# A token mixer and a gated feed-forward part on 8 cores: entering products re-ordered, splits ahead of statistics, W1 products in pairs

### Which function is being tuned?

```python
h = unfold_and_weigh(x)                       # 4096 tokens of 64 channels for each of 4 images
h = concat([cls_tok, h])
h = h + s5(ln(h), fwd) + flip(s5(flip(ln(h)), bwd))   # xs = scan(Lbar, B x); gelu(C xs + D x)
xf = ln(h)
H = gelu(xf @ W1 + b1)                        # 64 -> 256
probs = softmax(H @ Wg + bg)                  # 8 experts
assign = argmax(probs)
out = sum_e where(assign == e, probs[:, e] * (H @ Wd[e] + bd[e]), 0)
h = h + out
```

### Which lines change?

In the first function, the forward entering product of the third chunk and the two end products come before the last chunk's transposes, and ScalarE swaps the product's halves before it keeps the last chunk; the other own entering products follow in the first function, and the backward token kernel is made after them, in another bank, and kept later by ScalarE. The second backward entering product goes behind the first backward leaving products. In the feed-forward part, VectorE makes three of item 0's four splits before the statistics of item 1 and the fourth after them; all tiles use split products; the W1 products alternate between partitions 0 to 63 and 64 to 127, into four banks for either item; and the work of item 1 is placed at other tiles on all engines. The diff is cut to its core.

```diff
                     if d != way:
@@ -536,6 +546,31 @@
                     nc.tensor.matmul(g.pV[OWN][:, 0:256], g.LV[:, 2 * FWD + r, :], own(g.u, OWN, r)[:, 0:256],
                                      start=(r == 0), stop=False, skip_group_check=True)
                 enter_end(nc, g, OWN).then_inc(g.entered_forward, 1)
...
+
+            def first_end():
+
+                pe.wait_ge(g.first_made, 1)
+                pe.wait_ge(g.ki_made, 1)
+                nc.tensor.matmul(g.pFirst[:, 0:1], g.carry[:, CARRY_FIRST, :], g.uC[0:F, PRE:PRE + 1], start=True, stop=False,
+                                 skip_group_check=True)
+                nc.tensor.matmul(g.pFirst[0:F, 1:2], g.KI[:, FWD, 0, 0:F], g.uC[:, PRE:PRE + 1], start=False, stop=True,
+                                 skip_group_check=True).then_inc(g.end_made, 1)
+
+            def enter_own_back():
+
+                pe.wait_ge(g.u_made, CHUNKS + 1)
+                pe.wait_ge(w1_high, 1)
+                for r in range(2):
+                    last = nc.tensor.matmul(g.pBack[0][:, 256:512], g.LV[:, 2 * BWD + r, :], own(g.u, OWN, r)[:, 256:512],
+                                            start=(r == 0), stop=(r == 1))
+                last.then_inc(g.entered_back, 1)
+
+            def enter_own_last():
+
+                for r in range(2):
+                    last = nc.tensor.matmul(g.pForward[0][:, 256:512], g.LV[:, 2 * FWD + r, :], own(g.u, OWN, r)[:, 256:512],
+                                            start=(r == 0), stop=(r == 1))
+                last.then_inc(g.entered_forward, 1)
 
             pe.wait_ge(idle_made, 1)
             keep_warm(5, CH, 0)
@@ -571,9 +606,12 @@
             enter_end(nc, g, OTHER).then_inc(g.entered_other, 1)
             token_matrices(FWD)
             turn_out(CHUNKS - 1)
+            first_end()
+            enter_own_first()
+            turn_out_last()
+            enter_own_back()
+            enter_own_last()
             token_matrices(BWD)
-            turn_out_last()
-            enter_own_first()
 
         def scalar(act):
             def moments(p):
@@ -609,7 +647,7 @@
                 nc.scalar.activation(near[:], near[:], ACT.Copy, bias=-ROUND_INT).then_inc(done, 1)
 
             def keep_kernel(d):
-                act.wait_ge(w_out, 3 + d)
+                act.wait_ge(w_out, 3)
                 nc.scalar.copy(g.KI[:, d].rearrange("p i k -> p (i k)"), pToken[d]).then_inc(g.ki_made, 1)
 
             def entering():
@@ -701,10 +739,14 @@
             keep_kernel(FWD)
             keep_u(3)
             cosines(FWD)
-            keep_kernel(BWD)
-            keep_u(4)
+            act.wait_ge(g.end_made, 1)
+            nc.scalar.copy(g.X[:, FWD, 0:1], g.pFirst[:, 0:1]).then_inc(g.end_kept, 1)
+            nc.scalar.copy(g.end_raw[:], g.pFirst[0:F, 1:2]).then_inc(g.end_kept, 1)
             act.wait_ge(g.entered_forward, 1)
             swap_halves(nc, g.turned_forward[:, 0:256], g.pV[OWN][:, 0:256]).then_inc(g.forward_turned, 1)
+            act.wait_ge(g.last_turned, 1)
+            q = slice(256 * GROUP[CHUNKS - 1], 256 * GROUP[CHUNKS - 1] + 256)
+            nc.scalar.copy(g.u[:, :, q].rearrange("p r (h k) -> p h r k", h=2), of_blocks(pU)).then_inc(g.u_made, 1)
...
-    pFirst = bank[5]
-    pO = [bank[3], bank[3], bank[7][:, 416:480]]
-
-    pH = lambda i, h: (bank[0:2] if h == 0 else bank[4:6]) if i == 0 else (bank[0:2] if h == 0 else (bank[2], bank[0]))
+    pO = [bank[2], bank[3], bank[7][:, 416:480]]
+
+    pH = lambda i, h: bank[0:2] if h == 0 else bank[4:6] if i == 0 else bank[2:4]
     pG = (bank[2], bank[1], pEndG)
...
     def nth_part(i, h, par):
 
-        return 2 * (1 - par) + h + 1 if i == 0 else END_PART + 2 * h + par + 1
+        return 2 * par + h + 1 if i == 0 else END_PART + 2 * par + h + 1
+
+    HEIGHTS = {(0, 1): 1, (0, 0): 2, (1, 0): 3, (1, 1): 4}
...
     def tensor(pe):
-        def enter_forward(i):
-
-            q = item_quads(i)
+        def enter_back_second():
+
+            q = item_quads(1)
+            pe.wait_ge(freed_back, 1)
             for r in range(2):
-                last = nc.tensor.matmul(pForward[i][:, q], g.LV[:, 2 * FWD + r, :], own(g.u, OWN, r)[:, q], start=(r == 0), stop=(r == 1))
-            last.then_inc(g.entered_forward, 1)
-
-        def enter_back(i):
-
-            q = item_quads(i)
-            if i == 0:
-                pe.wait_ge(g.ki_made, 2)
-            else:
-                pe.wait_ge(freed_back, 1)
-            for r in range(2):
-                last = nc.tensor.matmul(pBack[i][:, q], g.LV[:, 2 * BWD + r, :], own(g.u, OWN, r)[:, q], start=(r == 0), stop=(r == 1))
+                last = nc.tensor.matmul(pBack[1][:, q], g.LV[:, 2 * BWD + r, :], own(g.u, OWN, r)[:, q], start=(r == 0), stop=(r == 1))
             last.then_inc(entered_back, 1)
...
-        def hide_first(par):
-
-            r = slice(F * par, F * par + F)
-            if par == 0:
-                pe.wait_ge(u_high, 1)
+        def hide(i):
+
+            low, high = (0, F), (F, 2 * F)
+            done = 4 * i
+            pe.wait_ge(u_high, i + 1)
+            if i == 0:
                 pe.wait_ge(freed_back, 3)
+            else:
+                pe.wait_ge(activated, 4)
             for h in range(2):
+                if (i, h) == (1, 1):
+                    pe.wait_ge(based, 1)
+                    pe.wait_ge(logits_kept, 1)
                 for weight in range(2):
-                    nc.tensor.matmul(pH(0, h)[par][:], g.W1P[weight][r, 128 * h:128 * h + 128], u[0][0][r, :],
-                                     start=(weight == 0), stop=False)
-            pe.wait_ge(u_made, 1)
+                    for par, (a, b) in enumerate((low, high)):
+                        nc.tensor.matmul(pH(i, h)[par][:], g.W1P[weight][a:b, 128 * h:128 * h + 128], u[i][0][a:b, :],
+                                         start=(weight == 0), stop=False)
+                if i == 1 and h == 0:
+                    low_halves(i, h)
             for h in range(2):
-                nc.tensor.matmul(pH(0, h)[par][:], g.W1P[0][r, 128 * h:128 * h + 128], u[0][1][r, :],
+                if i == 0 or h == 1:
+                    low_halves(i, h)
+
+        def low_halves(i, h):
+
+            pe.wait_ge(u_made, i + 1)
+            for par, (a, b) in enumerate(((0, F), (F, 2 * F))):
+                nc.tensor.matmul(pH(i, h)[par][:], g.W1P[0][a:b, 128 * h:128 * h + 128], u[i][1][a:b, :],
...
-
-        def hide(h, par):
-
-            r = slice(F * par, F * par + F)
-            if (h, par) == (0, 0):
-                pe.wait_ge(u_made, 2)
-                pe.wait_ge(activated, 4)
-            if (h, par) == (1, 0):
-                pe.wait_ge(logits_kept, 1)
-            if (h, par) == (1, 1):
-                pe.wait_ge(heightened, 1)
-            for value, weight in PARTS:
-                last = nc.tensor.matmul(pH(1, h)[par][:], g.W1P[weight][r, 128 * h:128 * h + 128], u[1][value][r, :],
-                                        start=((value, weight) == PARTS[0]), stop=((value, weight) == PARTS[-1]))
-            last.then_inc(hidden, 1)
...
@@ -1201,25 +1223,20 @@
             pe.wait_ge(gate_kept, min(i, 1) + 1)
             if i == 0:
                 pe.wait_ge(g.bias_here, 16)
-                pe.wait_ge(u_made, 2)
+                pe.wait_ge(logits_kept, 1)
             if i == 1:
-                pe.wait_ge(based, 1)
+                pe.wait_ge(heightened, HEIGHTS[1, 1])
             nc.tensor.matmul(pO[i][0:P, 0:n], gT[k, 0:P], g.bias[k].rearrange("k b c -> k (b c)")[:, 0:n],
...
-        def speak_whole(t):
-            if t == 0:
-                pe.wait_ge(gelued, 7)
-            for h in range(2):
-                pe.wait_ge(activated, 2 * (t % 2) + h + 1)
-                last = nc.tensor.matmul(pE[t % NE][:], whole[:, h, t % 2, 128 * (t // 2):128 * (t // 2) + 128], g.Wd[:, h, :],
-                                        start=(h == 0), stop=(h == 1))
-            last.then_inc(spoke, 1)
-
         def speak(i, t):
             n = tile(i, t)
-            pe.wait_ge(chosen, n - NE + 1)
-            if (i, t) == (0, WHOLE_TILES):
+            if n >= NE:
+                pe.wait_ge(chosen, n - NE + 1)
+            else:
+                pe.wait_ge(gelued, 7)
+                pe.wait_ge(activated, 4)
+            if n == 0:
                 pe.wait_ge(g.wd_low, 2)
             pe.wait_ge(parted, END_PART if is_end(i) else nth_part(i, 1, t % 2))
...
-        first_end()
-        pe.wait_ge(g.u_made, 5)
-        enter_back(0)
-        enter_forward(0)
         pe.wait_ge(end_kept, 2)
+        pe.wait_ge(g.ki_made, 2)
         within(FWD, 0, True)
         within(BWD, 0, True)
         bring_h(0)
-        enter_back(1)
         leave(BWD, 0)
+        enter_back_second()
         leave(FWD, 0)
         turn_in(0, BWD)
...
         turn_out(0)
-        hide_first(0)
-        hide_first(1)
+        hide(0)
...
         turn_in(1, BWD)
         turn_logits(0)
         turn_in_end()
```

(129 more changed lines are left out.)

### What did one profiled run look like?

One profiled execution on the slowest core, in us unless ns is written; L12 is line 12 of the kernel. 1 busy time (PEld: TensorE's weight loads), 2 busy tenths in 40 slices (PEclk: granted clock), 3 DMA queues, 4 the chain that ended last, 5 costly groups with the idle time before them and its releaser, 6 DMA issues.

```text
span 121.9 us, 1799 instructions; the slowest of 8 cores (119.1 to 121.9 us)
## 1 busy us (share of the span) xinstructions
PE 104.6 (86%) x523; PEld 74.5 (61%) x523; DVE 93.5 (77%) x260; ACT 57.9 (47%) x211; POOL 53.4 (44%) x110
## 2 busy tenths in 40 slices
PE   4979999999799989939996899499999964999930
PEld 2321997989699869716874554138655833577610
DVE  1689799999999785999585438899335699949882
ACT  4623998959789867875134832022807200000000
POOL 2669899898983800000070005405000705435880
PEclk9999999999999999997699999965569999999999
DMA  2699986000000000000000000000000010010011
GB/s 30 73 258 397 323 183 216 12 0 0 0 0 5 0 0 0 3 0 0 0 0 8 0 0 0 0 0 0 0 0 0 0 43 0 0 48 0 0 46 43
DMA packets 2832, 5.14 MB, mean 42 GB/s; under 512 B 318, under 2 KB 1214, under 8 KB 2822
## 3 DMA queue, kind: packets, MB, share of 16 engines
q1 hardware_dynamic: 2822, 5.03, 14.9%
HBM read 4.50 MB, written 0.52 MB: 41 GB/s over the span
## 4 chain that ended last, share of the span: by engine, by line
PE 46%; DVE 27%; ACT 7%; DMA 7%; POOL 6%; issue 4%; SPq 1%; DVEq 0%
PE bank L1229 16%; PE bank L453 10%; DMA a_img<-in_image 7%; DVE a_prod L367 4%; DVE b_hid L1588 3%; PE bank L1169 3%; ACT a_sq L592 2%; ACT b_whole L1307 2%; DVE b_half L1654 2%; PE bank L1207 2%; PE bank L1147 2%; POOL b_guess L1752 2%; POOL b_guess L1744 1%; ACT a_sq L587 1%; PE bank L1088 1%
## 5 line engine op out<-in xcount | busy, mean ns | idle before, releaser
L1229 PE MATMUL bank<-WdP,b_hid 128*128 128x512 f32 (+1 forms) x84 | 22.4, 420 | 1.3 <-DVE b_hid L1588 1.3
L1229 PEld LDWEIGHTS bank<-WdP,b_hid 128*128 128x128 f32 (+1 forms) x84 | 15.5, 190 | 7.9 <-issue 3.1
L1643 DVE TENSOR_TENSOR b_ms<-bank,b_gate 128x512 f32<-128x512 f32 (+1 forms) x17 | 11.7, 688 | 9.6 <-PE bank L1229 9.2
L367 DVE TENSOR_TENSOR a_prod<-bank,a_odd 128x512 f32<-128x512 f32 x24 | 15.3, 678 | 0.0
L1032 POOL TENSOR_TENSOR b_quarter<-b_half 128x256 f32<-128x256 f32 (+1 forms) x8 | 6.0, 749 | 14.7 <-DVE b_half L1654 14.5
L422 PE MATMUL bank<-a_idle 128*128 128x512 f32 (+1 forms) x14 | 8.2, 727 | 1.6 <-DVE a_y L297 1.6
L1036 POOL TENSOR_TENSOR b_res<-b_eighth,b_hs 128x128 f32<-128x128 f32 (+1 forms) x8 | 4.3, 537 | 10.8 <-DVE b_hs L1660 10.3
L1742 POOL TENSOR_SCALAR b_var<-b_mv 128x8 f32<-128x8 f32 x1 | 0.2, 237 | 18.4 <-DVE b_mv L1549 18.4
L367 DVE TENSOR_TENSOR a_prod<-bank,a_even 128x512 f32<-128x512 f32 x12 | 8.2, 681 | 0.1
L1654 DVE TENSOR_TENSOR b_half<-b_ms 128x256 f32<-128x256 f32 (+1 forms) x17 | 8.1, 483 | 0.0
L453 PE MATMUL bank<-a_earlier,a_prod 128*128 128x128 f32 x48 | 7.6, 294 | 0.2 <-DVE a_prod L367 0.2
(11 more groups left out here) (298 smaller groups left out, 251.8 us busy)
## 6 DMA issues: line engine op xcount, KB each, us to landing
a_odd<-in_odd SPq DMA_DIRECT2D x4, 264.0 KB, 9.2
a_img<-in_image SPq DMA_DIRECT2D x2, 512.0 KB, 8.0
a_even<-in_even SPq DMA_DIRECT2D x4, 256.0 KB, 9.3
ffn<-in_ffn SPq DMA_DIRECT2D x1, 672.0 KB, 8.3
tokens<-b_res SPq DMA_DIRECT2D x4, 128.0 KB
a_ssm<-in_ssm SPq DMA_DIRECT2D x1, 256.0 KB, 6.9
bias<-in_bias SPq DMA_DIRECT2D x1, 144.0 KB
small<-in_small SPq DMA_DIRECT2D x1, 82.0 KB, 2.6
```

Source lines behind the costliest of these rows:

```text
L367: vec.tensor_tensor(prod[:, k], wdyn[:, k].unsqueeze(1).broadcast_to([128, CHANNELS, PAIRS]), there, ALU.mult).then_inc(filtered, 1)
L1229: last = nc.tensor.matmul(pE[n % NE][0:P], hid[i][value][:, h, t % 2, 128 * (t // 2):128 * (t // 2) + P], WdP[weight][:, h, :], start=(k = ...
L1643: vec.tensor_tensor(ms[n % 2][0:P].rearrange("p (e f) -> p e f", e=EX), pE[n % NE][0:P].rearrange("p (e f) -> p e f", e=EX), gate[i][0:P, ...
```

### How fast was the old version?

| what | value |
|---|---|
| time, median of 3 runs | 124.5 us (124.39 to 125.75) |
| the profiled execution | 123.72 us |
| its span, slowest core (6) | 121.9 us (cores 119.1 to 121.9) |
| TensorE busy | 104.6 us (86%) |
| VectorE busy | 93.5 us (77%) |
| ScalarE busy | 57.9 us (47%) |
| GpSimd busy | 53.4 us (44%) |
| chain that ended last | PE 46%, DVE 27%, ACT 7%, DMA 7%, POOL 6%, issue 4% |
| split expert products (L1229), PE | x84, 22.4 us busy |
| granted clock, cores 4 to 7 | 0.969, 0.983, 0.942, 0.942 |

### What did the forecast say?

The prediction took VectorE's chain to bound the kernel before 47 us and badly used TensorE from 73 us; terms -0.7, -2.0, -2.5, -1.4, -3.0 and +1.1 sum to -8.5, so 116.0 us, 8 times in 10 between 113.0 and 120.5.

### Did it help?

Run time went down by 7.1%.

| | before | changed |
|---|---|---|
| time, median | 124.44 us (124.19 to 125.75, 4 runs) | 116.2 us (115.19 to 116.94, 4 runs) |
| ratio | | 0.929, 95% interval 0.919 to 0.939 |
| profiled execution: time, span | 123.72 us, 121.9 us (core 6) | 116.14 us, 114.4 us (core 1) |
| PE / DVE busy | 104.6 / 93.5 us | 97.3 / 93.0 us |

The account below looks back on a forecast made before the run.

Parts of the forecast that it names:

- earlier logits and gate: Item 1's logits come earlier, between tiles with splits ready, closing TensorE's idle 1.61 and 1.32 us: -3.0 us.
- The tile's 1.4 us: On TensorE, the tile that took 2.93 us at half clock takes 1.52 us: -1.4 us.
- Three whole tiles as split products: -2.0: On TensorE, three whole-float32 tiles taking 3.70 and 2.94 us become six split products each, 4.6 us: -2.0 us.
- Paired W1 products: -2.5: Item 1's W1 products, nine in 3.11 us at half clock, take 1.3 us for twelve, paired at full clock: -2.5 us.
- Entering part: -0.7: Before 47 us, VectorE starts 1.4 us earlier; about half comes back through later backward token kernel and product order: -0.7 us.
- +1.1 for the split ahead of the first gate: On VectorE, one split (copy and subtraction) now stands ahead of the first gate: +1.1 us.
- The way to no gain: First tiles wait for VectorE's splits, TensorE starves at 74 to 90 us, clock halves: 125.5 us; partial fall about 3 us.

### Why the total was right and most of its terms were wrong

The forecast was 116.0 us and the time 116.2, but that closeness is luck: the sum held by errors that offset each other.

- The main cause of the 8.2 us: item 1's gate comes earlier. From the second statistics to the first step of item 1's gate the kernel before takes 23.40 us at full clock and the changed one 18.50 on all cores. Of the 4.9 us, 1.95 is the fourth bank for item 1's W1 pieces, with what it allows: with three banks, the stretch took 20.45 us, as TensorE stood 1.82 us before the fourth piece until ScalarE had read the first one twice, and the last two pieces no longer overlapped. With item 1's old order and late splits as well it took 24.5 us or more, but half speed was part of that (at least 1.2 us), so the other 2.95 us are put down to the order of item 1's work as a whole and not to single steps. The forecast priced earlier logits and gate as the closing of two waits of TensorE behind the gate (1.61 and 1.32 us), 3.0 us, less 1.1 for a later first gate. The direction was right. But these waits only fell to 0.28 and 1.02 us, and the stretch that holds them, from the gate to the last products, went from 18.77 to 18.51 us at full clock. The gain lies ahead of the gate, the net 1.9 us measured 4.9, and the bank was not seen as a cause.
- The second cause is the clock. With TensorE given unread products in its three long waits, the kernel before took 67.86 us from the folded state to the last products on the cores at full clock, against 70.14 as it was (mean of the cores): 2.3 us. Its time was 123.42 us against 125.73 by the medians, but 122.94 against 123.73 by the lowest, so what the clock is worth in whole time is between 0.8 and 2.3 us. The changed kernel takes 62.72 us at full clock, so of the 7.4 us in this part 5.1 are order and 2.3 are clock; the 0.8 us that are left of the 8.2 are not put down to anything. The half speed at 54 to 62 us went with the entering part (see below); what kept the clock up later was not taken apart. The forecast had the clock only inside the terms for W1 and for one tile. The tile's 1.4 us was right in kind, but only three of the eight cores had it (2.83 to 2.93 us, now 1.67).
- "Three whole tiles as split products: -2.0" failed. With the three whole tiles put back, the stretch from the second statistics to the last products stayed at 37.0 us. TensorE's rows were shorter (4.70 against 5.42 us), so the saving was 0.7 us and not 2.0, as four of the whole products had been priced at a lowered clock (2.94 us, at full clock 1.98). And even that was worth nothing: the first gate, which VectorE makes, starts its multiplication 6.18 us after the second statistics for either, and a saving ahead of it turned into waiting.
- "Paired W1 products: -2.5" was mis-sized and laid to the wrong thing. The forecast took rows at half clock as the price of the old order, nine products in 3.11 us (scaled to twelve and less the 1.3 us expected, these give 2.8 and not 2.5). At full clock the twelve went from 2.71 to 1.68 us, 1.0 us. The alternation product by product had no part in it: with it undone the twelve took 1.67 us and the stretch stayed at 37.0 us. What the neighbouring pieces' overlap is worth by itself is not shown; it is inside the 1.95 us of the fourth bank. ScalarE then makes activations of about 0.6 us each from the pieces, so a faster TensorE could hardly have brought its last one much forward. The Trainium skill, TensorEngine Tiling (Array Packing), section PSUM Bottleneck, says that packing speeds up TensorE but not what empties PSUM. The rows fit that; that ScalarE was the limit is argued from them and was not tested apart.
- "Entering part: -0.7" failed as a step of the order of work. VectorE did start 1.3 us earlier after the folded state (0.29 us in place of 1.61), but all of it was given back: with this part alone the stretch from the folded state to the first statistics took 12.9 us, as on the undisturbed cores of before, and the time did not move beyond its interval (ratio 0.996, 0.989 to 1.003). What it did bring is the clock: the half speed that had made this stretch 13.9 to 14.1 us on four cores was gone. The backward token kernel's copy had got behind ScalarE's table load of 1.28 us, and TensorE waited 1.58 us for it. With the copy ahead of the load and the second backward product ahead of the leaving ones, the stretch took 12.1 us. The forecast named both effects and made their sum half of the gain; they took all. The Trainium skill, ScalarE: Activation LUTs, section What ACT_TABLE_LOAD costs, gives the load as 1283 ns, and the trace agrees with 1.28 us; the further drain that it adds is not seen here, since the next activation starts 0.01 us after the load and the load 0.02 us after the copy ahead of it.
- "+1.1 for the split ahead of the first gate" was right in size: from the second statistics to the first multiplication it is 6.18 us in place of 5.05.
- The way to no gain, by which splits starve TensorE and halve its clock, did not occur in the profiled run: VectorE's splits held TensorE up by 0.70 us, and the clock stayed at 1.00. With a longer wait, the 1.82 us of the missing bank, it did fall on five of eight cores.

The terms for the entering part, the whole tiles and the W1 products are 5.2 of the 8.5 us forecast; the first two gave nothing at full clock, and the third at most a part of the bank's 1.95 us. The other three add up to 3.3 (3.0 + 1.4 - 1.1). Measured were 7.4 us, 5.1 of order and 2.3 of clock.

### What carries over to other kernels?

Count time saved on the busiest engine only up to the next wait that another engine ends: a saving of TensorE's time on the first tiles, 2.0 us by the sum and 0.7 in the rows, was worth nothing, while one PSUM bank that removed a wait in the middle of TensorE's order was worth 1.95 us. Take the price of work from a core at full clock, and look at every core before one is explained. When a step is moved ahead, look at what now stands behind it on the same engine: a table load in front of a copy cost what the move had won.

### What did the runs show of the hardware that was not expected?

The same program, with the same wait, had its clock halved on some cores and not on others: after TensorE's 2.04 us of idleness near 53 us, four cores of the kernel before had 0.79 in the next stretch (54 to 62 us) and four had 1.00. With the wait filled, all eight had 1.00 there. The Trainium skill, TensorE: Matmul & The Clock Gate, section What's actually happening, says that the gate follows how busy the engine has lately been; the filled run agrees with that.

Half speed early in the kernel goes with a late core: in all profiles, the ten cores with a granted 0.79 to 0.91 between 5 and 20 us had their folded state at 46.8 to 48.2 us, the others at 44.4 to 46.8. This is one reason why the profiled executions of kernels with the same 37.0 us from the second statistics on ended at 116.14, 117.11 and 117.36 us (the changed kernel, the one without pairs, the one with whole tiles); without pairs three cores also lost 1.1 us at half speed on their way to the second statistics.

Products on 64 partitions that were issued three and three to the two halves took as long as those that alternated one by one, 1.67 against 1.68 us for twelve. Issued six and six, the twelve took 2.39 us at full clock, and three alone 0.96. Which of the neighbours overlap was not looked into.
